# Layer 3's rotary by a stream shuffle on VectorE, three norms on GpSimd, a context turned on the host, and values by token rows

### What does this kernel compute?

```python
B, S, D, H, HD = 128, 64, 128, 16, 8
def _L0(x, anchor, bank):              # experts
    nx = layer_norm(x) * gamma + beta
    q, k, v = nx @ Wq, bank @ Wk, bank @ Wv
    evidence = softmax(q @ k.T * D**-0.5) @ v
    combined = concat([nx, evidence, anchor])
    routed = sum_e softmax(combined @ router_W + router_b)[e] * (silu(combined @ e_w1[e] + e_b1[e]) @ e_w2[e] + e_b2[e])
    g = sigmoid(silu(combined @ gate_w1 + gate_b1) @ gate_w2 + gate_b2)
    return x + g * (routed @ out_w + out_b)

def _layer(L, x, c, ctx, mask):        # L = 1, 2, 3
    xn = modulate(norm(x), c)
    q, k, v = split(xn @ qkv_w)                      # + bias in 1 and 2
    if L == 3: q, k = rope(q), rope(k)
    x = x + gate_sa * (softmax(q @ k.T / sqrt(HD)) @ v) @ proj_w    # no gate in 3
    q = norm(x) @ q_w                                # modulated in 3
    k, v = split((norm(ctx) if L == 2 else ctx) @ kv_w)
    if L == 3: q, k = rope(q), rope(k)
    x = x + (softmax(q @ k.T / sqrt(HD)) @ v) @ cproj_w             # masked in 1
    return x + gate_ff * (gelu(modulate(norm(x), c) @ fc1_w + b1) @ fc2_w + b2)

def rope(t):
    t1, t2 = t[..., :4], t[..., 4:]
    return concat([t1 * cos - t2 * sin, t2 * cos + t1 * sin])
```

### What does the change do?

- Layer 3's queries and keys come from one product each. VectorE swaps the halves of every block of 32 partitions with `stream_shuffle`, out of PSUM into `rot`, and then multiplies by cosine and sine and adds. The swapped copies of the four weights are gone from the layer's load.
- The norms ahead of self-attention (`1a`, `2a`, `3a`) are applied on GpSimd and no longer on VectorE.
- The context is also passed in turned, and each group's `cT` is loaded by a DMA. The two transposes and the copy for each group are gone.
- Values are made by two matmuls of 128 tokens by 128 features, where eight of 64x64 stood. ScalarE then spreads them into `vb` with four activations on 64x128 where two on 64x256 stood.
- All places and PSUM banks are set anew (only one of the lists is shown).

```diff
 PLACES = {
...
-    "nT0": "23 40 45 56 189 907 1098 1346 1660 1935 2140 2444 2685 2939 3214 3461 3762 4007 4260 4553 4816 5042 5316 5576 5833 6096 6350 6621 6867 7157 7422 7661",
+    "nT0": "22 29 39 45 168 892 1081 1331 1605 1859 2121 2377 2653 2901 3175 3429 3682 3939 4193 4474 4744 4992 5243 5507 5778 6029 6291 6560 6815 7075 7332 7590",
...
+HALVES_SWAPPED = [i ^ 16 for i in range(32)]
...
                 for G in groups:
                     sp.dma_start(G.x[:], token_rows(x_rows, G.n)).then_inc(x_in, 16)
+                    sp.dma_start(G.cT[:], io["ctxT"][G.n]).then_inc(turned_in, 16)
                     sp.dma_start(G.ctx[:], token_rows(c_rows, G.n)).then_inc(ctx_in, 16)
...
-        def pe_turn_in(pe, G):
...
-            b = claim(pe, (G.n, "in"))
-            for t in range(TT):
-                ins = pe.transpose(b[:, t * 128:(t + 1) * 128], G.ctx[:, t, :], ident)
-            ins.then_inc(*tick("pe", ("mm", (G.n, "in"))))
...
         def pe_values(pe, G, tag, src, w):
 
             b = claim(pe, (G.n, tag, "v"))
-            parity = w.rearrange("f (g e d) -> f g e d", e=2, d=HD)
-            for b2 in range(2):
-                for p in range(TT):
-                    tok, a = (2 * p + b2) * S, (b2 * TT + p) * S
-                    for e in range(2):
-                        ins = pe.matmul(b[S * e:S * e + S, a:a + S].rearrange("k (g d) -> k g d", d=HD), src[:, tok:tok + S],
-                                        parity[:, :, e, :], start=True, stop=True)
+            for p in range(TT):
+                ins = pe.matmul(b[:, p * 128:(p + 1) * 128], src[:, p * 128:(p + 1) * 128], w, start=True, stop=True)
             ins.then_inc(*tick("pe", ("mm", (G.n, tag, "v"))))
...
-        on_pool = ("1b", "2b", "3b", "2c", "0")
+        on_pool = ("1a", "2a", "3a", "1b", "2b", "3b", "2c", "0")
...
-            src = tile(name)[:, 0:T].rearrange("k (h d) -> k h d", d=HD)
-            dst = G.vb[:].rearrange("k b p m o i s -> k (b p m o) i s")
-            for e in range(2):
-                end = [("free", name), ("vb", G.n, tag)] if e else []
-                act.activation(dst[S * e:S * e + S, :, HD * e:HD * e + HD, 0], src[S * e:S * e + S], ACT.Copy).then_inc(*tick("act", *end))
+            src = tile(name)[:, 0:T].rearrange("k (p h e d) -> k p h e d", p=TT, e=2, d=HD)
+            dst = G.vb[:].rearrange("k b p m o i s -> k b p (m o) i s")
+            for b2 in range(2):
+                for e in range(2):
+                    end = [("free", name), ("vb", G.n, tag)] if b2 and e else []
+                    act.activation(dst[S * e:S * e + S, b2, :, :, HD * e:HD * e + HD, 0], src[S * b2:S * b2 + S, :, :, e, :], ACT.Copy)\
+                        .then_inc(*tick("act", *end))
...
-            both = (G.n, tag, n)
-            dve.wait_ge(*done("mm", both))
-            dve.tensor_tensor(seqs(dst[:]), seqs(tile(both)[:, 0:T]), wide(K_COS), ALU.mult).then_inc(*tick("dve", ("cos", G.n, tag, n)))
-            dve.tensor_tensor(seqs(G.rot[:]), seqs(tile(both)[:, T:2 * T]), wide(K_SIN), ALU.mult)\
-                .then_inc(*tick("dve", ("free", both), ("sin", G.n, tag, n)))
+            src = (G.n, tag, n)
+            dve.wait_ge(*done("mm", src))
+            dve.stream_shuffle(G.rot[:], tile(src)[:, 0:T], HALVES_SWAPPED).then_inc(*tick("dve", ("swapped", G.n, tag, n)))
+            dve.tensor_tensor(seqs(dst[:]), seqs(tile(src)[:, 0:T]), wide(K_COS), ALU.mult)\
+                .then_inc(*tick("dve", ("free", src), ("cos", G.n, tag, n)))
+            dve.wait_ge(*done("swapped", G.n, tag, n))
+            dve.tensor_tensor(seqs(G.rot[:]), seqs(G.rot[:]), wide(K_SIN), ALU.mult).then_inc(*tick("dve", ("sin", G.n, tag, n)))
             dve.wait_ge(*done("sin", G.n, tag, n))
             dve.tensor_tensor(dst[:], dst[:], G.rot[:], ALU.add).then_inc(*tick("dve", (name, G.n, tag)))
...
         def pe_evidence(pe, G):
             pe.wait_ge(*done("pd", G.n))
+            if G.n >= NS:
+                pe.wait_ge(ctx_loaded[G.stream], 16 * (G.n // NS))
+            else:
+                pe.wait_ge(ctx_in, 16 * NS)
...
-                put_turned(G, "q", tag, L, wq, w["rot"][:, 2 * cross, :], [before], G.xn, ready)
+                put_product(G, "q" + tag, (tag, "q"), PE_MM, [(wq, G.xn[:])], before, wait=[ready], layer=L)
...
-                put_turned(G, "k", tag, L, wk, w["rot"][:, 2 * cross + 1, :], before, src, ready)
+                put_product(G, "k" + tag, (tag, "k"), PE_MM, [(wk, src[:])], *before, wait=[ready], layer=L)
...
                 sp.dma_start(G.ctx[:], token_rows(c_rows, n)).then_inc(ctx_loaded[G.stream], 16)
+                sp.wait_ge(*done("mm", (n - NS, "3x", "k")))
+                sp.wait_ge(*done("mm", (n - NS, "3x", "v")))
+                sp.dma_start(G.cT[:], io["ctxT"][n]).then_inc(turned_loaded[G.stream], 16)
...
-           3: [("qkv", 3), ("proj", 1), ("q", 1), ("kv", 2), ("cproj", 1), ("fc1", 4), ("fc2", 4), ("rot", 4)]}
+           3: [("qkv", 3), ("proj", 1), ("q", 1), ("kv", 2), ("cproj", 1), ("fc1", 4), ("fc2", 4)]}
...
+    out["ctxT"] = np.ascontiguousarray(w["ctx_1024"].reshape(NG, T, D).transpose(0, 2, 1))
```

More of the change, by code:

```diff
@@ L608, in build @@
         ctx_loaded = [sem(f"next_ctx_loaded_{n}") for n in range(NS)]
+        turned_loaded = [sem(f"next_turned_ctx_loaded_{n}") for n in range(NS)]
         mask_loaded = [sem(f"next_mask_loaded_{n}") for n in range(NS)]
@@ L618, in build @@
         x_in, ctx_in, masks_in = sem("first_x_loaded"), sem("first_ctx_loaded"), sem("first_masks_loaded")
+        turned_in = sem("first_turned_ctx_loaded")
         route_out, route_in = sem("route_table_written"), sem("route_table_spread")
-        nums = [s.num for s in (*sems.values(), *stored, *x_loaded, *ctx_loaded, *mask_loaded, *probs_out, *probs_in, *keys_in, *parted)]
+        nums = [s.num for s in (*sems.values(), *stored, *x_loaded, *ctx_loaded, *turned_loaded, *mask_loaded, *probs_out, *probs_in, *keys_in, *parted)]
         assert sorted(nums) == list(range(min(nums), max(nums) + 1))
@@ L789, in copies @@
             return G.n // NS * len(attentions) + attentions.index(tag) + 1
-        def pe_turn_in(pe, G):
-            if G.n >= NS:
-                pe.wait_ge(ctx_loaded[G.stream], 16 * (G.n // NS))
-            else:
-                pe.wait_ge(ctx_in, 16 * NS)
-            b = claim(pe, (G.n, "in"))
-            for t in range(TT):
-                ins = pe.transpose(b[:, t * 128:(t + 1) * 128], G.ctx[:, t, :], ident)
-            ins.then_inc(*tick("pe", ("mm", (G.n, "in"))))
         def pe_product(pe, name, pairs):
@@ L1292, in layer_loaded, with put_product @@
                 pe.wait_ge(layer_in[L], 16)
-        def put_product(G, name, tile_name, cost, mats, *after, wait=(), layer=None):
+        def put_product(G, name, tile_name, cost, mats, *after, wait=(), layer=None, reach=None):
             def emit(pe):
@@ L1298, in emit @@
                     layer_loaded(pe, G, layer)
+                if reach is not None:
+                    pe.wait_ge(*reach)
                 for w in wait:
@@ L1327, in add_gated @@
             put(G, "x" + tag, "dve", DVE_256, lambda dve: dve_residual(dve, G, (tag, "back"), False, tag), "bk" + tag, gives=[(tag, "back")])
-        def put_turned(G, name, tag, L, straight, turned, before, src, ready):
-            def emit(pe):
-                layer_loaded(pe, G, L)
-                pe.wait_ge(*done(*ready))
-                pe_two_products(pe, (G.n, tag, name), [[(straight, src[:])], [(turned, src[:])]])
-            put(G, name + tag, "pe", 2 * PE_MM, emit, *before, takes=[((tag, name), 1)])
         def queries(G, tag, L, cross, before, ready, bq):
@@ L1377, in emit @@
                 pe_values(pe, G, tag, src, w["kv"][:, 1, :] if cross else w["qkv"][:, 2, :])
-            put(G, "v" + tag, "pe", PE_MM + 0.06, emit, *before, takes=[((tag, "v"), 1)])
-            put(G, "vb" + tag, "act", ACT_VALUES, lambda act: act_values(act, G, tag), "v" + tag, gives=[(tag, "v")])
+            put(G, "v" + tag, "pe", PE_MM + 0.02, emit, *before, takes=[((tag, "v"), 1)])
+            put(G, "vb" + tag, "act", 1.08, lambda act: act_values(act, G, tag), "v" + tag, gives=[(tag, "v")])
         def attention(G, tag, masked, *also):
@@ L1444, in put_block0 @@
             norm(G, "0", [(n - NS, "x3"), "loadx"] if n >= NS else [], (x_loaded[G.stream], 16 * (n // NS)) if n >= NS else (x_in, 16 * NS), None, None, G.xn, 0)
-            put_product(G, "k0", ("0", "k"), PE_MM, [(w0k[:], G.cT[:])], "c in", *([(n - NS, "km3x"), (n - NS, "kp3x")] if n >= NS else []), wait=[("c", n)])
+            turned = (turned_loaded[G.stream], 16 * (n // NS)) if n >= NS else (turned_in, 16 * NS)
+            put_product(G, "k0", ("0", "k"), PE_MM, [(w0k[:], G.cT[:])], *(["loadc", (n - NS, "x3")] if n >= NS else []), *([(n - NS, "km3x"), (n - NS, "kp3x")] if n >= NS else []), reach=turned)
             def act_k0(act):
@@ L1516, in put_visit @@
```

(10 more changed lines are left out.)

### Where does the old version spend its time?

How to read it: one execution, slowest core, us unless ns; L and a number is a source line. 1 busy time by engine, 2 the same in 40 slices (tenths; PEclk the granted TensorE clock), 3 DMA queues, 4 the chain that set the end, 5 groups by cost and what they waited for, 6 DMA issues and landing times.

```text
span 2358.3 us, 78148 instructions
## 1 busy us (share of the span) xinstructions
PE 2183.4 (93%) x31356; PEld 1745.8 (74%) x31356; DVE 1941.1 (82%) x4304; ACT 1992.9 (85%) x4421; POOL 840.3 (36%) x1006
## 2 busy tenths in 40 slices
PE   6988999999999999999999999999999999999875
PEld 5766777777777777777777777777778777787664
DVE  5777888888888888889888888888888988889763
ACT  4887988889888888988888998888988888888864
POOL 2233432334343333344343433333333333334321
PEclk9999999999999999999999999999999999999997
DMA  4011111111111111011111111110111111111010
GB/s 157 28 45 34 36 39 40 47 37 47 42 37 46 41 40 39 32 55 38 41 52 34 38 45 48 40 48 31 38 46 38 40 46 40 35 41 37 32 35 24
DMA packets 116737, 100.82 MB, mean 43 GB/s; under 512 B 24417, under 2 KB 111393, under 8 KB 116001
## 3 DMA queue, kind: packets, MB, share of 16 engines
q1 hardware_dynamic: 113936, 95.37, 12.4%
q10 hardware_dynamic: 2448, 0.45, 0.1%
HBM read 28.55 MB, written 4.29 MB: 14 GB/s over the span
## 4 chain that ended last, share of the span: by engine, by line
PE 49%; ACT 24%; DVE 17%; issue 3%; POOL 2%; DMA 2%; SPq 0%; DVEq 0%; POOLq 0%; ACTq 0%
PE psum L828 10%; PE psum L870 8%; PE psum L805 7%; PE psum L855 6%; DVE mx L1075 5%; PE psum L886 5%; DVE wide L1077 5%; ACT xn L968 4%; ACT wide L996 4%; ACT wide L1429 3%; PE psum L900 3%; PE psum L959 2%; ACT L905 2%; PE psum L839 2%; ACT L1429 2%
## 5 line engine op out<-in xcount | busy, mean ns | idle before, releaser
L1051 POOL TENSOR_SCALAR km<-kT,konst 128x256 f32<-128x256 f32 x384 | 357.8, 943 | 376.3 <-ACT kT L910 187.9
L1075 DVE TENSOR_REDUCE mx<-psum 128x16 f32<-128x1024 f32 x320 | 388.8, 1215 | 62.0 <-PE psum L855 60.2
L996 ACT ACTIVATE wide<-psum 128x1024 f32<-128x1024 f32 x384 | 386.1, 1017 | 43.5 <-PE psum L870 41.7
L870 PE MATMUL psum<-konst,wide 128*128 128x128 f32 x3072 | 403.1, 275 | 19.4 <-DVE wide L1077 16.6
L1077 DVE TENSOR_TENSOR wide<-psum,mx 128x1024 f32<-128x1024 f32 x320 | 391.7, 1224 | 11.0
L870 PEld LDWEIGHTS psum<-konst,wide 128*128 128x128 f32 x3072 | 347.4, 141 | 66.6 <-DVE wide L1077 34.3
L1084 POOL TENSOR_TENSOR qT<-wide 128x256 f32<-128x256 f32 x192 | 153.1, 798 | 616.2 <-ACT wide L1019 580.8
L950 POOL TENSOR_SCALAR wide<-x,mv,rstd 128x128 f32<-128x128 f32 x256 | 205.0, 807 | 443.7 <-ACT rstd L933 434.0
L828 PE MATMUL psum<-xn,layer 128*128 128x256 f32 x1152 | 300.2, 393 | 18.1 <-ACT xn L968 15.4
L968 ACT ACTIVATE xn<-psum,table 128x64 f32<-128x64 f32 x896 | 287.6, 406 | 29.6 <-PE psum L959 27.7
L828 PEld LDWEIGHTS psum<-xn,layer 128*128 128x128 f32 x1152 | 207.2, 193 | 65.1 <-ACT xn L968 24.3
(11 more groups left out here) (157 smaller groups left out, 4146.6 us busy)
## 6 DMA issues: line engine op xcount, KB each, us to landing
wide<-wide SPq DMA_DIRECT2D x384, 128.0 KB, 2.1
wide<-probs_by_expert SPq DMA_DIRECT2D x32, 384.0 KB, 3.4
km<-kT SPq DMA_DIRECT2D x384, 32.0 KB, 1.8
x<-in_x_dram SPq DMA_DIRECT2D x32, 128.0 KB, 2.4
ctx<-in_ctx_dram SPq DMA_DIRECT2D x32, 128.0 KB, 2.3
out_dram<-x SPq DMA_DIRECT2D x32, 128.0 KB, 2.1
layer<-in_layer_dram SPq DMA_DIRECT2D x2, 896.0 KB, 6.8
layer<-in_layer_dram SPq DMA_DIRECT2D x1, 1280.0 KB, 10.3
```

What stands on the lines that cost most here:

```text
L870: ins = pe.transpose(b[:, p, t:t + 128], G.ss[:, 2 * c + rr, a:a + 128], ident)
L996: act.activation(G.pT[:, c].rearrange("k p h q -> k p (h q)"), two_banks(name), ACT.Exp, scale=SCALE)\
L1051: pool.tensor_scalar(G.km[:, j, :], G.kT[:], konst[:, K_OWN + j:K_OWN + j + 1], None, ALU.mult)\
L1075: dve.tensor_reduce(top, heads(s), AX_X, ALU.max).then_inc(*tick("dve", ("max", G.n, tag, c)))
```

### What were the times without the change?

| | before |
|---|---|
| median of 3 runs | 2361.85 us (2357.19 to 2364.32) |
| the profiled execution, its span | 2360.13 us, 2358.3 us |
| granted TensorE clock, mean | 0.991 |
| TensorE busy | 2183.4 us, 93% |
| VectorE busy | 1941.1 us, 82% |
| ScalarE busy | 1992.9 us, 85% |
| GpSimd busy | 840.3 us, 36% |
| chain that ended last | PE 49%, ACT 24%, DVE 17%, issue 3%, POOL 2%, DMA 2% |
| norm application on GpSimd (`L950`), 128x128 of `x` | 256 instructions, mean 807 ns |
| copy of a 64x128 block from PSUM on ScalarE (`L1156`) | 64 instructions, mean 265 ns |
| copy of the turned context on ScalarE (`L910`, `cT`) | 32 instructions, 11.9 us busy |

### What was expected?

TensorE, busy 96% in the middle, was taken to pace the kernel. All 62 us off it would give 2300 us; 12 us taken back for more waiting, with ScalarE nearly full, gave 2312 us, range 2278 to 2350 us.

### Did it help?

Run time went up by 0.78%.

The changed kernel takes 2378.53 us (median, 2375.9 to 2379.01) against 2362.06 us (2357.19 to 2364.32): 1.0078 of the time before, 95% interval 1.0064 to 1.0093. It is slower by 16 us. TensorE has less work, as forecast, and is busy a smaller part of a longer time.

A forecast was written before the change was run, and what follows sets the result against it.

The forecast's parts named there:

- TensorE's term: TensorE's queue: 128 second products gone, 55 us, and 32 pairs of transposes, 7 us; nothing counted for the values; 62 us off.
- ScalarE's term: Values' 768 activations on 64x128 at 0.265 us, 204 us for 155, less 12 us for context copies: +37 us.
- VectorE's term: 192 norm applications dropped, 64 us, and 128 shuffles added at 0.41 us, 53 us: about -11 us on VectorE.
- GpSimd's norms: GpSimd gains 155 us, to some 995 us; each group's chain waits about 0.9 us longer, mostly hidden by five groups in flight.
- The other side: ScalarE becomes pacer, passes dearer than 0.265 us, GpSimd's late norms on the chain: 2375 us; any slower result got 0.07.

### Why was the prediction wrong?

I forecast 2312 us (2278 to 2350 us) and gave a slower kernel 7%; measured are 2378.53 us against 2362.06 us.

**The main cause.** TensorE doesn't pace this kernel alone, so the work taken off it buys next to nothing, while in the order of the kernel before each piece of work that the change puts on another engine is paid for. With the 128 second products of layer 3 alone taken away, nothing put in their place, the kernel before took 2352.48 us: 55 us less in TensorE's queue, 9 us less time. In the same kernel and order the rotary with its shuffles took 2373.57 us (+15 us by the medians of its own rounds, 2358.31 us), the new values 2399.05 us (+39), and the three norms on GpSimd 2493.56 us (+132). None of the three is a gain by itself. The whole change in the old order took 2562.1 us (+202); the three parts add up to 186 us. The new order of pieces, for which I had counted nothing, wins 184 us of that back (2562.1 against 2378.53 us), and a loss of 16 us is left against 2362.06 us.

**The step that failed.** "TensorE paces the kernel, with the other two close behind, and each microsecond of its queue removed counts nearly whole as long as they keep up" was read from TensorE's 96% busy time in the middle, beside 88% of ScalarE and 85% of VectorE. From the 62 us off TensorE I took back only 12 us. The profile's page held the warning: the chain that ended last was 49% TensorE, 24% ScalarE, 17% VectorE. All three engines work through queues of fixed order with waits across; as I read the runs, many chains are nearly as long as the longest, and shortening one brings up the next. In the run without second products TensorE's share of the chain fell to 38% and the two others' rose to 53% together. In the changed kernel 104 us off ScalarE (half of the values' activations left out) gave 15 us, and half of the three norms on GpSimd left out gave nothing that can be told from the changed kernel (1.0056 against 1.0078 of the time before, with intervals that overlap). Work removed gave about a seventh to a sixth (a quarter, if TensorE's is taken as the 38 us by which its busy time fell). Work added cost a half to two thirds, but only the old order shows this: 59 us more on ScalarE cost 39 us, and 46 us more on VectorE 21 to 24 us.

**TensorE's term.** I counted 62 us off TensorE; its busy time fell by 53 us, 2183.4 to 2130.0. The size was near, what it was worth was not.

**ScalarE's term was too small.** I counted +37 us, and it was +69. The values' activations take 284 ns on 64x128, not 265, so they grew by 63 us and not by 49. The new order also brings 14 more table loads (293 against 279), at 1.283 us each 18 us, which I hadn't counted. With the 12 us of the context's copies gone, the three make up the 69 us. Halving the columns of an activation from 256 to 128 took it only from 404 to 284 ns, so by these two durations some 164 ns of each are fixed. The Trainium skill, in "VectorE: DVE Perf Modes", section "The TRN2 errata", has a formula for ScalarE from PSUM to SBUF: 172 cycles and, without a perf-mode multiplier, one for each column at 1.2 GHz. My estimate from it is 357 and 250 ns for the two forms, 143 ns of each fixed; the trace has both some 13% higher.

**VectorE's term was nearly right in size.** The shuffles took 57 us where I estimated 53, and the norms that left took 65 us with them. The product with the sine took 4 us more, 57 against 53 us. By these instructions VectorE lost about 4 us; its busy time, in which overlaps count once, fell by 18 us, and I had counted 11. That the shuffle is no cheaper than an arithmetic pass agrees with the Trainium skill, "VectorE: DVE Perf Modes", section "The perf-mode tier table", by which it has only the plain speed: 446 ns against 411 to 417 ns for a product with cosine or sine out of PSUM in the two kernels.

**GpSimd's norms.** I took them as hidden by the five groups in flight. This step failed too in the old order, where the three norms alone cost 132 us: a norm takes 1.6 us instead of 0.75, two of them meet and take 3.13 us, TensorE's queue stands behind them for 3.39 us, and its matmuls wait 102 us in total for norms on GpSimd (12 us before). With the whole change in the old order it was 108 us. In the new order 25 us of such waits are left, and halving the three norms gives no measurable gain. So the price of this move lies mostly in the order of the queues, not in GpSimd's load.

**The other side.** The strongest way to a slower kernel that I named was ScalarE as the pacer with the late norms on the chain, 2375 us. The time came out there, and ScalarE's share of the chain did rise from 24% to 37%, with activations dearer than I had priced them; but ScalarE isn't the pacer alone, as the 15 us for 104 us show, and in the new order half of the three norms left out gave no measurable gain. That 2375 us was so close is in part luck. A slower kernel was likelier than the 7% I gave.

**What stays open.** How the last 16 us divide over the parts in the new order. Undoing a part there doesn't tell: with the norms put back on VectorE the changed kernel took 2553.82 us, 175 us more, in an order that wasn't made for that; with the values put back it took 2380.39 us, and whether ScalarE's 53 us less was offset by TensorE's many small instructions or by the order, this run doesn't separate. Between the two profiled executions only 6 of 18 us arose between the first and the last group's start; 3 us lie ahead of it and 8 behind, where the granted TensorE clock was lower than before (0.85 against 0.92 from 2160 us on). The clock may also have a part in the large losses: with the norms put back TensorE was busy 61 us longer than in the changed kernel with the same number of instructions, at a mean clock of 0.951 against 0.982, and no run separates the clock from the waits. Whether a still better order of the new code exists wasn't tried, nor whether the kernel before without second products would gain more in an order of its own, and the context turned on the host wasn't timed alone.

### What carries over to other kernels?

When three engines with fixed queues are each busy over 80% and the chain of waits passes through all of them, don't price a change by the busiest engine: work taken off it may be worth a sixth, and work added to the others, in an order that wasn't made for it, a half or more. A move of pieces between engines has to be judged together with a new order for every queue, and undoing one part in an order made for the whole measures the mismatch (here up to 175 us), not the part. Look at the shares of the chain by engine, not only at the busy shares, before you say what a saving can be worth. Even they can promise too much: TensorE's share was 49%, and 55 us off its queue gave 9 us. So when the largest share is near a half, give the saving a wide range downward.

### What did the runs show of the hardware?

- The granted TensorE clock was lower in the runs in which TensorE was busy a smaller share of the span, though not in strict order. Its mean was 0.991 before (busy 93%), 0.982 in the changed kernel (90%), 0.961 for the whole change in the old order (85%) and 0.951 with the norms put back (86%). In the changed kernel it is 1.00 (2.4 GHz) in the middle, and the loss is at the ends. From 44 to 52 us it was 0.50 (1.2 GHz) with TensorE busy throughout, after a start in which TensorE was busy 19.0 of 40 us; the kernel before, busy 22.0 of its first 40 us, had 1.00 there. The first group's evidence product, four instructions in both kernels, starting at 42.9 us, took 1.19 us against 0.68 us before. The rows from 2160 us to the end, first the kernel before, then the changed one:

```profile
2160.00:2358.00 198.00, 152.25 (x2141) 118.45 (x2140) 124.66 (x257) 135.25 (x292) 53.21 (x66) 0.92 0.10 31
```

```profile
2160.00:2376.00 216.00, 164.15 (x2076) 126.27 (x2076) 136.44 (x300) 143.99 (x327) 68.34 (x82) 0.85 0.10 30
```

  Some of the 8 us behind the last group's start may come from this clock; no run separates that.
- A product with the sine was no faster with its input in SBUF than in PSUM: 444 ns after, 413 ns before, for 128x256.
- GpSimd's norm blocks took 808 ns with 448 of them as with 256 (807 ns), and its key copies 943 ns in both kernels: 153 us more of its work did not slow it, and VectorE's passes over 128x1024 took 1216 and 1225 ns, where they had taken 1215 and 1224 ns.
